# Attention blocks: the division of the weighed values is moved from TensorE transposes to 32x32 squares on VectorE, and three projections and the feed-forward matmuls are placed anew

**Trace summary.** The page is one execution under the profiler, slowest core; times in us unless marked ns, Lnnn a source line. Parts: engine busy times, 40 slices in busy tenths (PEclk is TensorE's granted clock), DMA queues, the critical chain, the costliest instruction groups (busy, mean ns, idle before and its releaser), DMA issues.

```text
span 676.9 us, 16763 instructions
## 1 busy us (share of the span) xinstructions
PE 648.3 (96%) x5376; PEld 551.1 (81%) x5376; DVE 387.5 (57%) x1052; ACT 448.5 (66%) x956; POOL 247.4 (37%) x265
## 2 busy tenths in 40 slices
PE   8689999999999999999999999999999999999984
PEld 8578788888888788888888898888888788888763
DVE  4567666767667653535262626262625776777644
ACT  4357877778787865747474746565656777877652
POOL 4427526443354534141313422222313544563100
PEclk9979999999999999999999999999999999999998
DMA  4746655457686772424242626252524577564210
GB/s 135 198 134 199 194 146 164 134 157 192 182 236 183 193 178 79 129 85 125 76 136 71 167 73 151 86 154 69 157 77 138 136 192 194 166 159 143 73 50 32
DMA packets 94517, 93.82 MB, mean 139 GB/s; under 512 B 17440, under 2 KB 84384, under 8 KB 94448
## 3 DMA queue, kind: packets, MB, share of 16 engines
q1 hardware_dynamic: 90848, 87.21, 45.7%
q10 hardware_dynamic: 2736, 3.34, 1.8%
q0 software_dynamic: 864, 2.40, 1.2%
HBM read 28.69 MB, written 6.29 MB: 52 GB/s over the span
## 4 chain that ended last, share of the span: by engine, by line
PE 76%; issue 6%; DVE 5%; DMA 5%; ACT 4%; SPq 2%; ACTq 1%; POOL 0%; DVEq 0%; POOLq 0%
PE ps_s L548 13%; PE ps_o L613 12%; PE ps_t L594 10%; PE ps_d L679 8%; PE ps_d L668 8%; PE ps_a L494 6%; PE ps_d L642 4%; PE ps_o L494 4%; PE ps_t L589 3%; DMA stack<-stack 2%; PE ps_d L632 2%; PE ps_d L649 2%; DVE ps_s L858 1%; SPq L393 1%; ACT v_c L1127 1%
## 5 line engine op out<-in xcount | busy, mean ns | idle before, releaser
L1138 ACT ACTIVATE probs<-ps_t 128x512 f32<-128x512 f32 x384 | 227.4, 598 | 142.6 <-PE ps_t L594 139.0
L852 DVE TENSOR_REDUCE mx<-ps_s 128x2 f32<-128x512 f32 x288 | 194.9, 689 | 166.8 <-PE ps_s L548 164.5
L548 PE MATMUL ps_s<-stack 96*128 96x256 f32 x576 | 131.3, 311 | 6.7 <-DVE mx L858 3.0
L594 PE MATMUL ps_t<-stack 100*128 100x256 f32 x576 | 116.4, 284 | 1.3 <-ACT probs L1138 1.3
L858 DVE CUSTOM_DVE_ANT_0 ps_s<-ps_s,bias 128x256 f32<-128x256 f32 x192 | 78.1, 448 | 56.0 <-PE ps_s L548 55.1
L548 PEld LDWEIGHTS ps_s<-stack 96*128 96x128 f32 x576 | 91.8, 192 | 15.0 <-DVE mx L858 6.9
L613 PE MATMUL ps_o<-probs,v_c 128*32 128x256 f32 x1520 | 92.0, 382 | 0.5 <-ACT kf L1061 0.5
L594 PEld LDWEIGHTS ps_t<-stack 100*128 100x128 f32 x576 | 89.1, 190 | 3.3 <-ACT probs L1138 2.4
L1308 POOL TENSOR_TENSOR q_parts<-qf,q_parts 128x512 fp32r<-128x512 f32 x23 | 29.2, 1270 | 142.8 <-ACT q_parts L1087 142.8
L1341 POOL COPY bias_c<-bias_a 128x512 bf16<-128x512 bf16 x24 | 14.6, 609 | 159.8 <-issue 97.9
L613 PEld LDWEIGHTS ps_o<-probs,v_c 128*32 128x32 f32 x1520 | 44.6, 109 | 31.2 <-issue 0.7
(11 more groups left out here) (140 smaller groups left out, 1049.9 us busy)
## 6 DMA issues: line engine op xcount, KB each, us to landing
stack<-q_parts SPq DMA_DIRECT2D x144, 128.0 KB, 2.8
stack<-k_parts SPq DMA_DIRECT2D x144, 128.0 KB, 2.6
stack<-stack SPq DMA_DIRECT2D x96, 192.0 KB, 3.4
x_wait<-res SPq DMA_DIRECT2D x16, 256.0 KB, 2.3
xq<-x_wait SPq DMA_DIRECT2D x16, 256.0 KB, 3.2
xkv<-in_ctx SPq DMA_DIRECT2D x16, 256.0 KB, 3.9
res<-x_wait SPq DMA_DIRECT2D x16, 256.0 KB, 2.8
raw<-in_mask SPq DMA_DIRECT2D x16, 256.0 KB, 4.7
```

Source lines behind the costliest of these rows:

```text
L548: last = mm(ps_s[slot % 2][:, q * TOKENS:(q + 1) * TOKENS], q_stack[j][b.p][0:STACK_ROWS, slab, q * P:(q + 1) * P], k_stack[0:STACK_ROWS], ...
L594: last = mm(ps_t[slot % 2][:, k * TOKENS:(k + 1) * TOKENS], k_stack[0:MAX_ROWS, k * P:(k + 1) * P], q_stack[j][c.p][0:MAX_ROWS, slab, :], ...
L852: nc.vector.tensor_reduce(mx[b.p][:, :, place[0], place[1], place[2]], ps_s[slot % 2][:].rearrange("p (t q) -> p t q", t=HALVES), AXIS.X, ...
L1138: nc.scalar.activation(probs[:, probs_at(block_of(slot), slot % BLOCK_SLOTS)], ps_t[slot % 2][:], ACT.Exp, scale=SCALE).then_inc(exp_done, 1)
```

**Timings so far.**

- profiled execution, its own time: 678.76 us
- its span: 676.9 us
- TensorE (PE) busy: 648.3 us, 96%
- weight loads (PEld): 551.1 us, 81%
- ScalarE (ACT) busy: 448.5 us, 66%
- VectorE (DVE) busy: 387.5 us, 57%
- GpSimd (POOL) busy: 247.4 us, 37%
- granted TensorE clock, mean: 0.989

**Reference program.**

```python
def _mha(xq, xkv, Wq, bq, Wk, bk, Wv, bv, Wo, bo, mask, h):
    q, k, v = ...  # x @ W + b, split into 16 heads
    scores = jnp.einsum('bhqd,bhkd->bhqk', q, k) / jnp.sqrt(jnp.float32(dk))
    scores = jnp.where(mask, scores, jnp.float32(-1000000000.0))
    prob = jax.nn.softmax(scores, axis=-1)
    out = jnp.einsum('bhqk,bhkd->bhqd', prob, v)
    return out.transpose(0, 2, 1, 3).reshape(b, lq, d) @ Wo + bo
x = tgt + _mha(tgt, tgt, sWq, sbq, ..., tgt_mask, H)
x = x + _mha(x, encoder_out, cWq, cbq, ..., src_tgt_mask, H)
x = x + (jax.nn.relu(x @ W1 + b1) @ W2 + b2)
# second layer: the same attention without biases, then
out = jnp.einsum('bsd,ed->bse', concat, W_O) + residual
return (out - mu) * jax.lax.rsqrt(var + LN_EPS) * gamma + beta
```

**Patch.** The transposes on TensorE (`turn_sums`, `turn_ctx`) go, and so does ScalarE's copy of a block to `sums` (only the last unit keeps its old way). VectorE turns each weighed block by squares of 32x32 from `ps_o` into `ps_d[0]` or into `sums`, divides it into `ps_d[1]`, and turns the result by squares back into `sums`, from where ScalarE adds the bias. The rows of the output weights and the bias of v are reordered on the host to fit. The projections of q and k begin in slots 2 and 4 (before: 4 and 5), the output projection in slot 6 (before: 7, 6 and 6 by stage). The feed-forward matmuls stand in slots 9, 9, 11, 11 and four times 14 (before: 9, 10, 10, 11 and 12, 13, 14, 14).

```diff
-    "pe_turn_sums": (3, 3), "dve_normalise": (3, 3), "pe_turn_ctx": (6, 5, 5), "act_take_ctx": (6, 5, 5),
-    "pe_project_out": ((7, 7), (6, 6), (6, 6)), "dve_residual": (8, 7), "dve_norm": 7, "pool_rstd": 9,
-    "dve_centre": 11, "dve_norm_out": (14, 15), "pe_hidden": (9, 10, 10, 11), "act_relu": (9, 10, 10, 11),
-    "pe_ffn_out": (12, 13, 14, 14), "dve_ffn_residual": (14, 15),
+    "dve_turn_weighed": (12, 1), "dve_divide": (0, 2), "act_take_ctx": (1, 5),
+    "pe_project_out": (6, 6), "dve_residual": 7, "dve_norm": 7, "pool_rstd": 9,
+    "dve_centre": 11, "dve_norm_out": (14, 15), "pe_hidden": (9, 9, 11, 11), "act_relu": (9, 9, 11, 11),
+    "pe_ffn_out": (14, 14, 14, 14), "dve_ffn_residual": (15, 15),
...
-    "pe_q": (4, 4), "dve_take_q": 4, ... "pe_k": (5, 5), ... "act_take_v": 1,
+    "pe_q": (2, 2), "dve_take_q": 4, ... "pe_k": (4, 4), ... "act_take_v": 0,
...
-            def turn_sums(d, q):
...
-                    last = nc.tensor.transpose(ps_d[q][:, g * P:(g + 1) * P], sums[:, g, q * P:(q + 1) * P], ident[:])
-            def turn_ctx(d):
...
-                        last = nc.tensor.transpose(ps_d[0][:, f * TOKENS + q * P:f * TOKENS + (q + 1) * P],
-                                                   ctx_tok[:, q, f * P:(f + 1) * P], ident[:])
...
-            def normalise(d, q):
...
+            def weighed_at(unit, j):
+                return sums[:, 0:2].rearrange("p s q -> p (s q)") if j == 0 and in_sbuf(unit) else ps_d[0][:]
+            def turn_weighed(c, j):
+                reached(dve, pv_mm, c, BLOCKS, j + 1)
+                if j == 0:
+                    reached(dve, normed, c, BLOCKS, BLOCKS, back=1)
+                else:
+                    reached(dve, normed, c, BLOCKS, 1)
+                    reached(dve, d_done, c, 1, 1, back=1)
+                nc.vector.transpose(weighed_at(c, j), ps_o[:]).then_inc(sums_out, 1)
+            def divide(d, j):
+                reached(dve, sums_out, d, BLOCKS, j + 1)
+                of = weighed_at(d, j).rearrange("p (g c f) -> p g c f", g=2, f=32)
+                by = rcp[:, j].rearrange("p (g c) -> p g c", g=2)
+                nc.vector.reciprocal(by, of[:, :, :, HEAD]).then_inc(rcp_set, 1)
+                reached(dve, d_done, d, 1, 1, back=1)
+                reached(dve, rcp_set, d, BLOCKS, j + 1)
+                divided = ps_d[1][:, j * TOKENS:(j + 1) * TOKENS]
+                nc.vector.tensor_tensor(divided.rearrange("p (c g f) -> p g c f", g=2, f=HEAD), of[:, :, :, 0:HEAD],
+                                        by[:, :, :, None].broadcast_to([P, 2, TOKENS // 32, HEAD]), ALU.mult).then_inc(normed, 1)
+                reached(dve, normed, d, BLOCKS, j + 1)
+                reached(dve, ctx_out, d, HALVES, j + 1, back=1)
+                nc.vector.transpose(sums[:, 2 + j], divided).then_inc(ctx_turned, 1)
...
+                    for j, of in ((0, c), (1, d)):
+                        if of.valid and not is_last(of) and k == AT["dve_turn_weighed"][j]:
+                            turn_weighed(of, j)
...
-            def take_sums(c, half):
...
-                nc.scalar.copy(sums[:, 2 * half:2 * half + 2],
-                               ps_o[:].rearrange("p (g q) -> p g q", g=2)).then_inc(sums_out, 1)
...
+            def take_ctx(d, f):
...
+                nc.scalar.activation(ctx_feat[:, f], sums[:, 2 + f], ACT.Identity,
+                                     bias=col(d.stage, "v")[:, f:f + 1]).then_inc(ctx_out, 1)
```

More of the change, by code:

```diff
@@ L51 @@
 AT = {
-    "pe_turn_sums": (3, 3), "dve_normalise": (3, 3), "pe_turn_ctx": (6, 5, 5), "act_take_ctx": (6, 5, 5),
-    "pe_project_out": ((7, 7), (6, 6), (6, 6)), "dve_residual": (8, 7), "dve_norm": 7, "pool_rstd": 9,
-    "dve_centre": 11, "dve_norm_out": (14, 15), "pe_hidden": (9, 10, 10, 11), "act_relu": (9, 10, 10, 11),
-    "pe_ffn_out": (12, 13, 14, 14), "dve_ffn_residual": (14, 15),
+    "dve_turn_weighed": (12, 1), "dve_divide": (0, 2), "act_take_ctx": (1, 5),
+    "pe_project_out": (6, 6), "dve_residual": 7, "dve_norm": 7, "pool_rstd": 9,
+    "dve_centre": 11, "dve_norm_out": (14, 15), "pe_hidden": (9, 9, 11, 11), "act_relu": (9, 9, 11, 11),
+    "pe_ffn_out": (14, 14, 14, 14), "dve_ffn_residual": (15, 15),
     "act_max_hi": (8, 0), "dve_max_lo": (9, 1), "pe_turn_max": (10, 3), "act_take_max": (10, 3),
-    "pe_weigh": (8, 0), "act_take_sums": (11, 1),
+    "pe_weigh": (8, 0),
     "pool_bias": 1, "pool_hand_over": 14, "pool_bias_t": 14, "pe_count": 3, "dve_some": 3,
-    "pe_q": (4, 4), "dve_take_q": 4, "act_part_q": 5, "pool_lo_q": 6, "pe_k": (5, 5), "act_take_k": 6, "act_part_k": (7, 6, 6), "pool_lo_k": 8,
+    "pe_q": (2, 2), "dve_take_q": 4, "act_part_q": 5, "pool_lo_q": 6, "pe_k": (4, 4), "act_take_k": 6, "act_part_k": (7, 6, 6), "pool_lo_k": 8,
     "pe_fill_v": (4, 5), "act_load_ffn": 14, "act_last_sums": 9, "pe_last_residual": 9, "pe_last_sums": 12, "dve_last_normalise": 12, "pe_last_ctx": 13, "pe_last_weigh": 12,
-    "act_k_first": (13, 4), "act_turn_joint": (2, 8), "pe_v": ((12, 14), (12, 13), (12, 14)), "act_take_v": 1, "act_x_hi": 14, "pool_x_lo": 14,
+    "act_k_first": (13, 4), "act_turn_joint": (2, 8), "pe_v": ((12, 14), (12, 13), (12, 14)), "act_take_v": 0, "act_x_hi": 14, "pool_x_lo": 14,
 }
@@ L92, in __init__, with in_sbuf @@
         self.batch = self.u - BATCH * self.stage
+def in_sbuf(unit):
+    return unit.stage == 1 or unit.u_min == 2 * BATCH
 def reached(eng, sem, unit, per, count, back=0):
@@ L134, in work @@
                 has_stage = ahead in STAGED and 0 <= u < UNITS
-                out.append((u // BATCH if has_stage else 0 <= u < UNITS, u >= 2))
+                out.append((u // BATCH if has_stage else 0 <= u < UNITS, u >= 2, ahead == -2 and u == 2 * BATCH))
         return out
@@ L308, in build @@
         m_turned, s_mm, t_mm, pv_mm = sem("m_turned"), sem("s_mm"), sem("t_mm"), sem("pv_mm")
-        sums_turned, ctx_turned, o_mm = sem("sums_turned"), sem("ctx_turned"), sem("o_mm")
+        ctx_turned, o_mm = sem("ctx_turned"), sem("o_mm")
         hid_mm, ffn_mm = sem("hid_mm"), sem("ffn_mm")
@@ L617, in weigh_values @@
                 last.then_inc(pv_mm if groups[-1] == 1 else last_pv, 1)
-            def turn_sums(d, q):
[L621 to L624, removed]
-                    last = nc.tensor.transpose(ps_d[q][:, g * P:(g + 1) * P], sums[:, g, q * P:(q + 1) * P], ident[:])
-                last.then_inc(sums_turned, 1)
-            def turn_ctx(d):
-                reached(pe, normed, d, 2, 2)
-                for f in range(HALVES):
-                    for q in range(HALVES):
-                        last = nc.tensor.transpose(ps_d[0][:, f * TOKENS + q * P:f * TOKENS + (q + 1) * P],
-                                                   ctx_tok[:, q, f * P:(f + 1) * P], ident[:])
-                last.then_inc(ctx_turned, 1)
             def project_out(d, m):
@@ L638, in project_out @@
                     reached(pe, ctx_out, d, HALVES, HALVES)
+                    reached(pe, d_done, d, 1, 1, back=1)
                 w_out = wo[d.stage]
@@ L757, in step @@
                             project_v(a, m)
-                    if d.valid and k == AT["pe_turn_ctx"][d.stage]:
-                        turn_ctx(d)
                     if a.valid and not filling and k == AT["pe_count"]:
@@ L764, in step @@
                             turn_max(of, j, a)
-                    for q in range(HALVES):
-                        if d.valid and k == AT["pe_turn_sums"][q]:
-                            turn_sums(d, q)
                     for m in range(HALVES):
@@ L792, in step @@
                     for m in range(HALVES):
-                        if d.valid and k == AT["pe_project_out"][d.stage][m]:
+                        if d.valid and k == AT["pe_project_out"][m]:
                             project_out(d, m)
@@ L959, in normalise_last @@
                 heads = slice(BLOCK_SLOTS * f, BLOCK_SLOTS * (f + 1))
-                if f == 0:
-                    reached(dve, ctx_turned, c, 1, 1, back=1)
                 for q in range(HALVES):
@@ L967, in normalise_last @@
                     dve.wait_ge(last_rcp, HALVES * f + q + 1)
-                    nc.vector.tensor_tensor(ctx_tok[:, q].rearrange("p (s r) -> p s r", r=HEAD)[:, heads],
-                                            by_head[:, heads, 0:HEAD], rcp[:, q, heads, None].broadcast_to([P, BLOCK_SLOTS, HEAD]),
-                                            ALU.mult).then_inc(last_normed, 1)
+                    nc.vector.tensor_tensor(ctx_tok[:, q, f * P:(f + 1) * P].rearrange("p (i g r) -> p g i r", i=4, g=2),
+                                            by_head[:, heads, 0:HEAD].rearrange("p (g i) r -> p g i r", g=2),
+                                            rcp[:, q, heads].rearrange("p (g i) -> p g i", g=2)[:, :, :, None
+                                            ].broadcast_to([P, 2, 4, HEAD]), ALU.mult).then_inc(last_normed, 1)
             def lo_x(e):
@@ L1023, in step @@
```

(50 more changed lines are left out.)

**Outcome.** Change in run time: +5.9%.

The kernel after takes 719.64 us (median of four runs, 719.1 to 720.27), the kernel before 679.52: ratio 1.0591, 95% interval 1.0568 to 1.0614. It is slower by 40 us; 650 us was forecast.

The account below looks back on a forecast made before the run. TensorE was taken to bound the kernel; 30 to 32 us from transposes and 2 to 5 us from feed-forward blocks gave near 644 us, and 3 to 8 us of waits led to 650 us, range 641 to 664.

Parts of the forecast that it names:

- the sum: Whole step: 30 to 32 us and 2 to 5 us saved on TensorE, 3 to 8 us lost to waits, giving 650 us.
- shortening TensorE's stream shortens the step: TensorE, busy 161.1 of 164 us in stage 0, sets the time, as long as VectorE keeps up.
- What leaves the stream: Transposes of 0.80 and 0.40 us, plus about 0.1 us per block: 1.3 to 1.4 us for each of 23 units.
- ScalarE would stay out of the way: ScalarE loses a copy and was expected to hold nothing up; no cost was given.
- waits in row maxima alone: Slots 0 to 2, lumped VectorE work: TensorE loses 0.2 to 0.5 us in 16 units, 3 to 8 us in all.
- The mean share of VectorE: Added transposes cost VectorE 2.2 us a unit, from about 15.3 us of 22 to about 17.5 of 20.6.
- The feared case: 32x32 transposes from and to PSUM take twice the assumed time; TensorE waits, about 690 us; chance of slower 0.07.
- Three feed-forward blocks fewer: In each of 8 units, at 0.1 to 0.2 us a block, they save 2 to 5 us.
- the longer score pair behind a full-precision block: Two score matmuls last longer behind full-precision work, so each block that goes gives back about 0.1 us more.

**Why the prediction was wrong.**

**The main cause is the new places of q and k, not the division.** With q's and k's projections put back into slots 4 and 5 (and ScalarE's copy of v back into slot 1) and the rest of the change kept, the kernel took 688.3 us and not 719.6. With only these places changed in the kernel before, and its transposes left on TensorE, it took 709.6 us and not 679.6. The same 30 to 31 us either way. The other parts of the change cost 9 to 10 us, either way too.

**The step that failed: the sum had no term for moving q and k.** The prediction priced what left TensorE's stream and took the order of the rest as free. In every unit read here TensorE's matmuls run in the order of the program, so what stands between a matmul and the next one that needs an answer to it is what hides the answer's way through other engines. k's projection writes the bank in which the count and the turned maxima lie; ScalarE must copy the maxima and VectorE must read the count first. In the kernel before, 4.11 us of other matmuls lay between them in a unit of stage 1, q's projection among them. In the kernel after, q's projection had gone ahead, the transposes were gone and k had come a slot nearer: 0.7 us of work for a way of 2.28 us. This wait is 28.7 us in all. It was not the only one: q's projection waited for the copy of v, the output projection for ScalarE's bias step, the scores of slot 6 for row maxima; in that unit 2.91 us of lateness against 1.20 us gained. With q alone back in slot 4, right ahead of k, the largest wait vanished, but the time fell only to 705.2 us: the other waits stayed, and the count came to wait for the turned block, 12.3 us in all. With VectorE's read of the count put ahead of the division, 24.6 of the 28.7 us were still waited, now for ScalarE's copy, which stands behind an exponential and another step on ScalarE.

**The claim that shortening TensorE's stream shortens the step did not hold even without the new places.** What leaves the stream was priced rightly: 1.3 to 1.4 us for each of 23 units was forecast, and in the unit read 0.79 and 0.41 us of transposes came off, with about 0.1 us beside each (the turned maxima ahead of the one take 0.14 us from start to start and took 0.22; k's projection behind the other took 1.50, and 1.41 behind score matmuls in stage 0, 109.30 to 110.71). Yet with q and k put back the kernel was 1.2% slower than before (1.009 to 1.015). In its stages 0 and 1 all of the freed time turned into new waits: from the first weighing matmuls to those behind the last feed-forward part it was 460.5 us, and 460.9 in the kernel before. The 1.2% came in stage 2: from there to the last weighing matmuls it was 161.8 us, and 151.4 before.

Two of these waits were tested in the kernel with q and k back. ScalarE's bias step stood behind an exponential of slot 5 that comes out of TensorE just ahead of the output projection; one slot earlier took 11.9 us off, to 676.4 us, 0.6% under the kernel before. And VectorE now frees the bank of the weighed values, which ScalarE's copy did before, so the count matmul in slot 3 waits for it (11.5 us); leaving out half of the columns of VectorE's squares and division took 10.0 us off, to 678.3 us. The prediction said that ScalarE would stay out of the way, which it did not. It had looked for waits in row maxima alone, at 3 to 8 us; matmuls waiting for row maxima went from 5.5 to 12.4 us, which is as forecast and a small part of the loss. What it missed are the other hand-overs.

**The mean share of VectorE was forecast well and did not help.** 2.2 us more for a unit were forecast; busy time rose from 387.5 to 441.3 us, 2.3 us for each of 23 units. The transposes took 721 and 450 ns, where 689 and 425 were taken from other instructions. The feared case, transposes twice as long, did not happen; the time came out slower by a mechanism that was not among those named.

**Three feed-forward blocks fewer were worth nothing.** 2 to 5 us were forecast. The half step with these matmuls took 21.81 us before (314.84 to 336.65) and 21.79 after (334.01 to 355.80). The forecast took the longer score pair behind a full-precision block (0.44 us from start to start, against 0.24) for a cost of the change of kind. That holds where a block goes away, as the transposes did. Where blocks are joined, it does not: a block of 4 feed-forward matmuls took 1.54 us (323.65 to 325.19 before), one of 16 took 6.72 (347.62 to 354.34 after), so 12 more cost 0.43 each, and 4 at that price would be 1.73. The short block is cheaper by as much as the score pair behind it is longer.

**What stays open is stage 2.** The better kernel, at 676.4 us, gains 6.7 us in its profiled execution on the one before in stages 0 and 1 (454.2 against 460.9) and loses 7.1 in stage 2 (158.6 against 151.4). In its four middle steps (92.0 us against 90.0) VectorE is busy for 76.4 us, against 67.4 before, and matmuls wait for its row maxima and for the turned block. That its layer norm work is what is too much there is read from these waits and was not tried by itself. The last two steps lose 6.7 us, and there the granted clock differs (third figure from the end; the better kernel, then the one before):

```profile
617.58:661.44 43.86, 36.76 (x271) 26.96 (x270) 23.23 (x71) 21.44 (x47) 4.51 (x23) 0.84 0.17 51
```

```profile
625.04:662.25 37.21, 32.98 (x295) 25.19 (x294) 19.72 (x64) 22.90 (x50) 4.48 (x23) 1.00 0.21 63
```

From 625.3 to 632.1 us and from 649.2 to 656.0 the better kernel was granted a clock of 0.51 and 0.50, the lower of the two levels (1.2 GHz). In the 7.7 us before the first fall TensorE was busy for 6.0. The two output projections with their residuals took 4.87 and 5.25 us from start to start (627.60 to 632.47, 650.74 to 655.99), and 2.61 and 2.70 in the kernel before at 1.00. That is 4.8 of the 6.7 us. The kernel with q and k back shows the same: 42.70 us at a clock of 0.84 for these two steps. So part of what looks like the price of the division is clock; what made it fall was not tried.

**What to carry to other kernels.**

When a block of matmuls moves in an in-order stream, price the answers that it must wait for, and the answers that it used to hide for others, before counting what was saved; here 1.4 us could not be taken from a step without uncovering other waits. Work moved off the busiest engine comes back as a wait where the engine that now frees the bank is later than the one that did, so read from the trace who frees each bank and what stands ahead of that instruction. A two-way comparison (each part alone, in the old and in the new kernel) told the cause here better than the longest wait did. Compare by stage as well: a difference of 1% in the whole can be one stage alone.

**What the runs showed of the hardware.**

The 32x32 transposes on VectorE cost by the column: 721 ns for 512 columns of f32 in 128 partitions in the kernel after, 455 for 256 and 317 for 128 in the kernel with half of the columns; from PSUM to PSUM or to SBUF alike within 20 ns (721 and 707, 455 and 438). From 256 to 512 columns that is 1.04 ns a column, on top of about 0.19 us. The Trainium skill, "Vector Engine (DVE) Microarchitecture Reference", section 3.8, says that the array that does it is pipelined to sustain one element per cycle per lane; by the 0.96 GHz that the Trainium skill's "Trainium Kernel Development and Optimization" gives for VectorE under "NeuronCore Architecture" that makes an estimate of 1.04 ns, and the trace agrees. On TensorE, eight 128x128 transposes took 0.80 us from start to start, 0.10 us each, so that the four transposes of one weighed block cost TensorE less (0.40 us) than VectorE's squares of it (0.72 us). At a granted clock of 0.50 the matmuls of one output projection with its residual took 5.25 us from start to start, where they take 2.70 at 1.00.
